# Edge coverage from kept in-degrees, list gathers awaited by the histogram, and shorter list keys in a graph layer kernel

### Which function is being tuned?

```python
out_deg = jnp.maximum(segment_sum(ones, src), 1.0)
in_cnt = segment_sum(ones, dst)
t1 = feat @ W1
msg = t1[src] + feat[src] * feat[dst] @ W2
msg = msg / (jnp.sqrt(out_deg[src]) * jnp.sqrt(out_deg[dst]))[:, None]
embed = jnp.where(in_cnt[:, None] > 0, t1 + segment_sum(msg, dst), 0) + b
embed = leaky_relu(embed, 0.01)
embed = embed / jnp.maximum(jnp.linalg.norm(embed, axis=1), 1e-12)
out = layernorm(x + embed)
```

### What was edited?

The test by POOL, its masks, the matmuls over them and the flag in stage 1 are taken out. Instead `sums` copies each block's in-degree column to `degrees`; behind the last block DVE sums them, PE sums over partitions, and `flag` compares that plus the number of groups in reach with the number of edges plus groups. `reached` is found in `gather_tables` by three small instructions. For this `cnt` and `cb` are float32. `gT`, `cnt` and `ones_f` are set by DVE at the start of stage 2. Each list gather has a semaphore of its own; from group 4 on, each histogram group on DVE first waits for one of them, and `KEYS_AT` is 16. `list_keys` has five passes, three of them with the sets as the innermost dimension, and the cast of the low bits goes to ACT. The groups 3, 7 and 10 of every 11 are signed: 26 of 98.

```diff
-SIGN_PERIOD = 9
-SIGN_GROUPS = (4, 8)
+SIGN_PERIOD = 11
+SIGN_GROUPS = (3, 7, 10)
-KEYS_AT = 30
+KEYS_AT = 16
...
-                            in_offset=bass.IndirectOffsetOnAxis(ap=widx[:, s:s + 1], axis=0)).then_inc(s_wrow, 16)
+                            in_offset=bass.IndirectOffsetOnAxis(ap=widx[:, s:s + 1], axis=0)).then_inc(s_wrow[s], 16)
...
-                    pool.wait_ge(s_near1, 1)
-                    within(in_reach[:, :], near[0:1, 0:GROUPS], float(P), float(NEAR * P))
-                    pool.wait_ge(s_rel, 1)
-                    within(in_group[:, :], rel[:, 0:GE], 0.0, float(W - 1))
-                    pool.wait_ge(s_wkey, 1)
-                    within(in_window[:, :], wkey[:, 0, :, :].rearrange("p s e -> p (s e)"), 0.0, float(LKEYS - 1))
...
+                        link(nc.vector.tensor_scalar(in_reach[:, :], near[0:1, 0:GROUPS], float(P), float(NEAR * P),
+                                                     ALU.max, ALU.min))
+                        link(nc.vector.tensor_tensor(in_reach[:, :], in_reach[:, :], near[0:1, 0:GROUPS], ALU.is_equal))
+                        link(nc.vector.reduce_sum(reached[0:1, :], in_reach[:, :], axis=AX_X))
...
-                        dve.wait_ge(s_wrow, 16 * SETS)
+                        for i in range(SETS):
+                            dve.wait_ge(s_wrow[i], 16)
...
-                        nc.vector.tensor_single_scalar(wbits[:, 0, :, :], wedge[:, 0, :, :], P - 1, ALU.bitwise_and)
-                        nc.vector.tensor_single_scalar(wbits[:, 1, :, :], wedge[:, 0, :, :], 7, ALU.arith_shift_right)
-                        for s in range(SETS):
-                            last = nc.vector.tensor_scalar(wkey[:, 0, s, :], wedge[:, 1, s, :], thr[:, s:s + 1],
-                                                           float(LIST_N), ALU.subtract, ALU.min)
-                        link(last)
-                        link(nc.vector.tensor_scalar(wkey[:, 0, :, :], wkey[:, 0, :, :], -1.0, float(BLOCKS),
-                                                     ALU.max, ALU.mult))
-                        nc.vector.tensor_copy(wkey[:, 1, :, :], wbits[:, 0, :, :])
-                        nc.vector.tensor_tensor(wkey[:, 0, :, :], wkey[:, 0, :, :], wbits[:, 1, :, :],
-                                                ALU.add).then_inc(s_wkey, 1)
+                        turned = "p s e -> p e s"
+                        edge, of_src = wedge.rearrange("p k s e -> p k e s"), wbits.rearrange("p k s e -> p k e s")
+                        nc.vector.tensor_single_scalar(of_src[:, 0, :, :], edge[:, 0, :, :], P - 1, ALU.bitwise_and)
+                        nc.vector.tensor_single_scalar(of_src[:, 1, :, :], edge[:, 0, :, :], 7, ALU.arith_shift_right)
+                        link(nc.vector.tensor_tensor(wkey[:, 0, :, :], wedge[:, 1, :, :],
+                                                     thr[:, :].unsqueeze(2).to_broadcast([P, SETS, P]), ALU.subtract))
+                        nc.vector.sem_inc(s_lowbits, 1)
+                        key = wkey[:, 0, :, :].rearrange(turned)
+                        link(nc.vector.tensor_scalar(key, key, -1.0, float(LIST_N), ALU.max, ALU.min))
+                        nc.vector.scalar_tensor_tensor(out=wkey[:, 0, :, :], in0=wkey[:, 0, :, :], scalar=float(BLOCKS),
+                                                       in1=wbits[:, 1, :, :], op0=ALU.mult, op1=ALU.add
+                                                       ).then_inc(s_wkey, 1)
...
+                        if 4 <= g < KEYS_AT and g - 3 <= SETS:
+
+                            dve.wait_ge(s_wrow[g - 4], 16)
                         factor_hots(g)
-
-                    dve.wait_ge(s_total, 1)
-                    link(nc.vector.reduce_sum(total[0:1, :], total_ps[0:1, :], axis=AX_X))
-                    nc.vector.tensor_scalar(general[0:1, :], total[0:1, :], float(E + GROUPS), None,
-                                            ALU.not_equal).then_inc(s_flag, 1)
...
+                        if i == kept_by[0] - 1:
+                            act.wait_ge(s_lowbits, 1)
+                            nc.scalar.copy(wkey[:, 1, :, :], wbits[:, 0, :, :]).then_inc(s_lowf, 1)
...
-                    pe.wait_ge(s_masked, 1)
-                    for at in range(0, TAKEN, 512):
-                        n = min(512, TAKEN - at)
-                        last = nc.tensor.matmul(total_ps[0:1, 0:n], ones_b[:, :], taken[:, at:at + n],
-                                                start=(at == 0), stop=(at + n == TAKEN))
-                    last.then_inc(s_total, 1)
...
                         gathers(g)
-                        if g == 0:
-                            nc.gpsimd.memset(gT[:, :, :], 0.0)
-                            nc.gpsimd.memset(cnt[:, :, :], 0.0)
-                            nc.gpsimd.drain().then_inc(s_zero, 1)
...
+                            if n == len(ends) - 1:
+                                pe.wait_ge(s_indeg, 1)
+                                nc.tensor.matmul(win_ps[0:1, 0, 0:1], in_edges[:, :], ones_f[:, :],
+                                                 start=True, stop=True).then_inc(s_inall, 1)
...
+                        nc.vector.tensor_copy(degrees[:, n:n + 1], g_ps[:, of, D:D + 1])
...
+                        if n == len(ends) - 1:
+                            dve.wait_ge(s_uv, n + 1)
+                            nc.vector.reduce_sum(in_edges[:, :], degrees[:, :], axis=AX_X).then_inc(s_indeg, 1)
+
+                    def flag():
+
+                        dve.wait_ge(s_inall, 1)
+                        nc.vector.tensor_scalar(general[0:1, :], win_ps[0:1, 0, 0:1], reached[0:1, 0:1],
+                                                float(E + GROUPS), ALU.add, ALU.not_equal).then_inc(s_flag, 1)
...
                     place_hots(0)
+                    nc.vector.memset(gT[:, :, :], 0.0).then_inc(s_zero, 1)
+                    nc.vector.memset(cnt[:, :, :], 0.0).then_inc(s_zero, 1)
+                    nc.vector.memset(ones_f[:, :], 1.0).then_inc(s_zero, 1)
```

More of the change, by code:

```diff
@@ L130, in build @@
         s_basep = sem("s_basep"); s_setup = sem("s_setup"); s_bcast = sem("s_bcast")
-        s_widx = sem("s_widx"); s_wrow = sem("s_wrow"); s_wkey = sem("s_wkey")
+        s_widx = sem("s_widx"); s_wrow = [sem(f"s_wrow{i}") for i in range(SETS)]; s_wkey = sem("s_wkey"); s_lowbits = sem("s_lowbits"); s_lowf = sem("s_lowf")
         s_wtr = sem("s_wtr"); s_wtc = sem("s_wtc"); s_hot1 = sem("s_hot1")
@@ L173, in build @@
             widx = sb1("widx", [P, SETS], I32)
-            total = sb1("total", [1, 1], F32)
             words = yp_1[:, :, :].rearrange("p b e -> p (b e)").bitcast(I32)
@@ L202, in build @@
             assert GROUPS <= P
-            assert 3 * WWORDS + GROUPS * TILES + SETS * P + TAKEN // 2 + 1 <= ends_at[0] and 2 * TT <= 2 * WWORDS
+            assert 3 * WWORDS <= ends_at[0] and 2 * TT <= 2 * WWORDS
             starts_below = free[:, 0:ROW_CHUNKS * P // 2].bitcast(BF16).rearrange("p (c w) -> p c w", w=P)
@@ L287, in _ @@
                         pool.wait_ge(s_differ, at + 1)
-                    GE = GROUPS * TILES
-                    m = [0]
-                    def link(ins):
-                        m[0] += 1
-                        ins.then_inc(s_mask, 1)
-                        pool.wait_ge(s_mask, m[0])
-                    def within(mask, values, low, high):
-                        link(nc.gpsimd.tensor_scalar(mask, values, low, high, ALU.max, ALU.min))
-                        link(nc.gpsimd.tensor_tensor(mask, mask, values, ALU.subtract))
-                        link(nc.gpsimd.tensor_scalar(mask, mask, 0.0, None, ALU.is_equal))
-                    pool.wait_ge(s_near1, 1)
-                    within(in_reach[:, :], near[0:1, 0:GROUPS], float(P), float(NEAR * P))
-                    pool.wait_ge(s_rel, 1)
-                    within(in_group[:, :], rel[:, 0:GE], 0.0, float(W - 1))
-                    pool.wait_ge(s_wkey, 1)
-                    within(in_window[:, :], wkey[:, 0, :, :].rearrange("p s e -> p (s e)"), 0.0, float(LKEYS - 1))
-                    nc.gpsimd.memset(taken[:, GE + SETS * P:], 0.0)
-                    link(nc.gpsimd.tensor_copy(taken[:, GE:GE + SETS * P], in_window[:, :]))
-                    in_part = in_window[:, 0:GE]
-                    link(nc.gpsimd.tensor_scalar(in_part, dst_f[:, 0:GE], float(ND0), None, ALU.is_lt))
-                    nc.gpsimd.tensor_tensor(taken[:, 0:GE], in_part, in_group[:, :], ALU.mult)
-                    nc.gpsimd.tensor_copy(taken[0:1, GE + SETS * P:], in_reach[:, :]).then_inc(s_masked, 1)
                 @block.vector
@@ L591, in build @@
             gT = sb2("gT", [P, 2 * H, NEAR * P + W], F32)
-            cnt = sb2("cnt", [1, 2, NEAR * P + W], BF16)
+            cnt = sb2("cnt", [1, 2, NEAR * P + W], F32)
             pairs = sb2("pairs", [P, 2, 2, QT, 2], F16)
@@ L599, in build @@
             gb = sb2("gb", [P, H, P], F32)
-            cb = sb2("cb", [1, P], BF16)
```

(7 more changed lines are left out.)

21 lines of the change are left out of this document (8 added, 13 removed).

### What did one profiled run look like?

One profiled execution on the slowest core, in us unless ns is written; L12 is line 12 of the kernel. 1 busy time (PEld: TensorE's weight loads), 2 busy tenths in 40 slices (PEclk: granted clock), 3 DMA queues, 4 the chain that ended last, 5 costly groups with the idle time before them and its releaser, 6 DMA issues.

```text
span 1174.9 us, 31074 instructions
## 1 busy us (share of the span) xinstructions
PE 932.1 (79%) x13012; PEld 812.6 (69%) x13012; DVE 735.1 (63%) x1496; ACT 449.8 (38%) x1258; POOL 773.9 (66%) x699
## 2 busy tenths in 40 slices
PE   3505553057989999899899899989998998999893
PEld 3504452046878888788788788878887887888782
DVE  8969998952545665466465465645664664665433
ACT  6906874532323333333333233423432332433311
POOL 4975000067777777777777777777777777777730
PEclk9997555568999999999999899999999999999996
DMA  9000000744555555555555555555555555565530
GB/s 312 11 27 1 2 2 1 291 129 142 150 143 158 168 160 167 153 165 163 155 161 165 153 153 171 164 159 152 166 155 157 167 159 151 163 173 163 153 113 21
DMA packets 70165, 162.12 MB, mean 138 GB/s; under 512 B 12518, under 2 KB 38180, under 8 KB 70020
## 3 DMA queue, kind: packets, MB, share of 16 engines
q0 software_dynamic: 42192, 129.41, 39.2%
q1 hardware_dynamic: 27828, 30.67, 7.9%
HBM read 144.00 MB, written 16.03 MB: 136 GB/s over the span
## 4 chain that ended last, share of the span: by engine, by line
POOL 47%; PE 20%; issue 17%; DVE 12%; DMA 3%; POOLq 0%; ACT 0%; DVEq 0%
POOL y_rows L713 43%; PE g_ps L850 10%; POOL yp L278 4%; DVE hi_hot L366 3%; PE grp_ps L812 3%; PE emb_ps L886 3%; DVE lo_hot L375 3%; DMA y_rows<-y_parts,idx_tab 2%; PE win_ps L831 2%; DVE xs L453 2%; DVE yp L439 1%; PE uvT_ps L874 1%; PE grp_ps L818 1%; DVE yp L342 1%; DMA y_parts<-yp 0%
## 5 line engine op out<-in xcount | busy, mean ns | idle before, releaser
L713 POOL DMA_INDIRECT y_rows<-y_parts,idx_tab x648 | 689.5, 1064 | 203.9 <-issue 195.2
L850 PE MATMUL g_ps<-yp,counts 128*128 128x256 bf16 (+1 forms) x4263 | 560.4, 277 | 0.0
L746 ACT CAST counts<-win_ps 128x392 f16<-128x392 f32 x464 | 224.4, 485 | 581.1 <-PE win_ps L831 576.5
L850 PEld LDWEIGHTS g_ps<-yp,counts 128*128 128x128 f16 x4263 | 398.8, 99 | 51.1
L831 PE MATMUL win_ps<-key_hot,lo_hot 128*128 128x98 f16 x1856 | 165.3, 214 | 45.5 <-DVE lo_hot L954 43.9
L954 DVE TENSOR_TENSOR key_hot<-iota_h,pairs 128x1568 f16<-128x1568 f16 x116 | 113.1, 975 | 138.5 <-PE win_ps L831 132.6
L812 PE MATMUL grp_ps<-hot,y_rows 128*128 128x48 bf16 x3888 | 116.4, 186 | 75.2 <-DMA y_rows<-y_parts,idx_tab 74.7
L831 PEld LDWEIGHTS win_ps<-key_hot,lo_hot 128*128 128x128 f16 x1856 | 127.9, 101 | 66.1 <-DVE lo_hot L954 45.2
L812 PEld LDWEIGHTS grp_ps<-hot,y_rows 128*128 128x128 bf16 x3888 | 110.2, 97 | 90.2 <-DMA y_rows<-y_parts,idx_tab 88.2
L954 DVE TENSOR_TENSOR lo_hot<-iota_h,pairs 128x2048 f16<-128x2048 f16 x116 | 141.6, 1221 | 0.0
L540 PE MATMUL hist_ps<-hi_hot,lo_hot 128*128 128x50 bf16 x1232 | 63.5, 216 | 87.9 <-DVE lo_hot L375 87.8
(11 more groups left out here) (130 smaller groups left out, 676.7 us busy)
## 6 DMA issues: line engine op xcount, KB each, us to landing
y_rows<-y_parts,idx_tab POOLq DMA_INDIRECT x648
y_parts<-yp SPq DMA_DIRECT2D x6, 1344.0 KB, 5.1
xs<-in_x_dram SPq DMA_DIRECT2D x1, 6144.0 KB
xb<-in_x_dram SPq DMA_DIRECT2D x48, 128.0 KB
out_dram<-o_sb SPq DMA_DIRECT2D x48, 128.0 KB
src_i<-in_src_t_dram SPq DMA_DIRECT2D x1, 784.0 KB, 4.6
y_parts<-yp SPq DMA_DIRECT2D x1, 768.0 KB, 4.3
y_parts<-yp SPq DMA_DIRECT2D x1, 576.0 KB, 5.8
```

What stands on the lines that cost most here:

```text
L713: nc.gpsimd.indirect_dma_start(out=y_rows[:, g % RING, t, :], out_offset=None, in_=y_dram[:, :], in_offset=bass.IndirectOffsetOnAxis(ap=id ...
L746: nc.scalar.copy(counts[:, c % 2, :, i * WN:(i + 1) * WN], win_ps[:, i % 2, 0:KEYS].rearrange("p (d s) -> p s d", s=BLOCKS)).then_inc(s_cn ...
L850: last = nc.tensor.matmul(g_ps[:, c % 2, 0:n], counts[:, c % 2, s, :], yp_1[:, s, m * D:m * D + n], start=(s == 0 and m == PARTS - 1), sto ...
```

### How long did it take before?

| what | us |
|---|---|
| median of 3 runs | 1181.8 (1180.01 to 1183.22) |
| profiled execution, own time | 1176.7 |
| its span, first to last instruction | 1174.9 |
| stage 1, list lookup and first tables | 0 to 14.4 |
| stage 1, histogram on DVE | 14.4 to 189.5 |
| stage 1, hand-over to the degrees | 189.5 to 195.5 |
| stage 1, scaled features in three parts | 195.5 to 233.5 |
| stage 2, up to POOL's second group of gathers | 233.5 to 257.2 |
| stage 2, gathers | 257.2 to 1130.7 |
| stage 2, last blocks | 1130.7 to 1174.9 |

### Faster or slower?

Faster: a run takes 2.4% less time than it did.

The changed kernel takes 1152.51 us (median of 4 runs, 1150.63 to 1156.07) against 1180.9 us (1176.77 to 1183.22) for the kernel before, run beside it: ratio 0.9757, 95% interval 0.973 to 0.9784. The forecast was 1155.7 in a range of 1146 to 1168. The profiled execution took 1152.09 us, span 1150.2. Taken again, the same kernel gave 1149.06 (1148.14 to 1153.29).

What follows compares the result with a forecast made beforehand. DVE was taken to bound the histogram and POOL's gathers stage 2. The terms sum to -26.1 us: 1176.7 profiled becomes 1150.6, and with the 5.1 by which the median lies above, 1155.7, range 1146 to 1168.

Steps and rivals of the forecast that it cites:

- part 3: Histogram, DVE's waits for list gathers: 7.5 us instead of 9.33, so -1.8 us, ends -6 and +2.
- part 6: Stage 2: memsets moved to DVE give -2.5 us, added DVE work on degrees and float32 counts +2.0.
- Part 1: Histogram behind the list keys: deleting POOL's coverage test ends DVE's slow stretch of eight groups, -15.1 us.
- part 5: Hand-over behind the histogram: without PE's six matmuls for the total, the square root comes earlier, -1.8 us.
- Part 2: Histogram: five more groups signed by ACT each save DVE a low hot of 1.135 us, -5.7 us.
- rival (a): List gathers flow freely, only landings are waited for: 4.5 us less than the middle, 1151.2 us; chance 0.17.
- Part 4: List keys on DVE: five passes take 10.7 us instead of 12.70, -2.0 us; three small table instructions add +0.8.
- Rival (b): List keys: the three strided passes take twice as long, 1162.1 us; chance 0.12.
- The memset step: Start of stage 2: POOL's next gather 4.1 us earlier with the memsets on DVE, 1.6 taken back, -2.5 us.
- (c): Histogram: DVE's waits for list gathers are paid in pairs, 24 us instead of 7.5, 1172.2 us; chance 0.10.
- (d): Histogram: each of twelve list-gather waits is paid alone, 42.3 us instead of 7.5, 1190.5 us, slower than before; chance 0.03.
- (e): Histogram: the slow stretch was not the POOL test's doing and stays, 1170.8 us; chance 0.04.

Runs made afterwards that it cites:

- before_no_test: Kernel before without POOL's coverage test and PE's total, the flag set to zero by a memset; 1165.03 us, ratio 0.9831.
- before_copies: Kernel before plus three independent small copies of 81 elements on DVE behind the gather tables, none waiting for another; 1181.03 us, ratio 1.0005.
- before_sign11: Kernel before with only the signed groups of the kernel after, 26 of 98 instead of 21; 1178.43 us, ratio 0.9972.
- before_small: Kernel before plus the change's three chained small instructions on DVE behind the gather tables, result unused; 1174.43 us, ratio 0.9941.

### Why was the prediction right, and where its steps were not?

The forecast's 1155.7 lies 3.2 us above the result. Stage 1 gave 31.0 us where its terms had 25.6, stage 2 gave back some 1 to 4 where they had a gain of 0.5, and the kernel before ran at 1180.9 beside it, 0.9 under the median that the forecast set out from. That the sum came out so close is in part luck: part 3 and part 6 were off in opposite directions.

- **Part 1, POOL's test** (-15.1) and **part 5, the hand-over** (-1.8): together -16.9 forecast, -18.45 in before_no_test; most of the rest is the 1.2 us on the key instructions. From the last hot to the features it is 4.24 us (160.55 to 164.79) against 6.02: -1.8, with the table load the late one, as said.
- **Part 2, five more signed groups** (-5.7): -5.2. ACT is busy 99.0 of 108.0 us behind the keys, a little less tight than the forecast's 14.1 of 14.4, and DVE never stops there. Ahead of the keys ACT's first set does come late for PE; in the kernel after that costs DVE nothing, since it is waiting for the first landing then.
- **Part 3, the list gathers** (-1.8, ends -6 and +2): the step that was mis-sized. The wait fell from 9.33 to 2.64, -6.7. I took a middle between flowing and sticking; it flowed, rival (a), including the 2.7 us for the first landing, and the 2.64 lie under the 3 to 11 that I had named. What makes them flow was not in my argument: the waits are worth 1.25 us, and three small instructions that I had priced at their own time alone (+0.8 forecast, 0.62 more for the tables as a whole) suffice for it in the kernel before, in a way that stays open. By the inference of the Trainium skill ("SBUF — State Buffer", "Who interferes with whom") no gather would stick at all; the 30.55 us of before_copies and the 29.24 of before_sign11, beside nothing but hots, disagree, and the flow in the kernel after does not bear it out.
- **Part 4, the list keys** (-2.0): 12.70 to 11.31, -1.4. Four passes came at 2.15 to 2.37, the clamp at 2.62, above the 1.16 to 2.15 that I gave it. Rival (b) had the strided passes take twice as long; the AND and the shift were up by 0.2 at most, so only the clamp lost. On the Trainium skill's passage on 16-byte lines ("SBUF — State Buffer", "Specifications (TRN2)"): with a step of 128 elements every access of the turned passes crosses to a new line, and the penalty in these two is at most that 0.2 us.
- **The sum of stage 1**: -18.45 (parts 1 and 5 with the 1.2), -5.2, -6.7, -0.2 (keys from 11.52 in before_no_test to 11.31), +0.62, and -1.07 for a wait of DVE for PE that the kernel after doesn't have: -31.0, what the trace shows. That wait is of DVE in the kernel before:

```profile
26.22 1.23 DVE L375 TENSOR_TENSOR lo_hot<-iota_b,lo 128x2048 bf16<-128x2048 bf16 x1 [1.07 <-PE hist_ps L540]
```

- **Part 6, stage 2** (-0.5): a loss of some 1 to 4 instead, +3.7 by the means up to the last gather. The memset step failed. POOL's second group starts 14.40 us behind the first gather instead of 17.14, -2.7, about the -2.5 forecast, but the stage isn't shorter for it: with the memsets back on POOL it is as long as with them on DVE. The small work was forecast at +2.0; the one run without it is 3.2 shorter, inside the scatter. The gathers did get slower, 1,080 ns on the mean and 1,082 in the second profile, where I had called myself wrong from 1.08 us on: by that sign this part was wrong. How much of it is DVE's added work, the mechanism that I had priced, and how much is the way the two meet, no run separates.
- Rivals (c), (d) and (e) didn't happen: one wait, no pairs, no slow stretch.

### What carries over to other kernels?

Price stages against each other with more than one profiled execution: the same stage 2 varied by 5 to 7 us here, more than the terms in question. Look at small instructions for what they do to a neighbour engine, not for their own time alone, and keep a DVE pass in memory order where its faster rate matters. Before a run is taken to show that some instructions do something, ask what else they move: here they also shifted the moment at which two engines meet. Moving a fixed job off the engine that sets the pace can gain nothing, as the two memsets did here.

### What did the runs show of the hardware that I had not expected?

- An indirect gather on POOL beside back-to-back hots on DVE went through in 0.94 to 1.81 us, or not until DVE stopped: 30.10, 30.09, 29.24, 30.55 and, where DVE ran into a wait, 7.57 us. Three chained DVE instructions of 0.2 us each ahead of the hots were enough for the former; with three unchained copies of the same size it was the latter (30.55 us). Whether the stops or the shifted moment decide is open.
- A float32 clamp of 1,920 elements takes 1.16 us in memory order and 2.62 us with a step of 128 elements; an AND and a shift on int32 take 2.14 and 2.13, and 2.37 and 2.29.
- The POOL test slowed DVE's small key instructions too: fifteen took 4.20 us beside it and 3.02 without, and 3.01 in before_small, where the test was in the kernel but not running beside them.
